# Attention layers of a graph network: stored one-hot tiles are loaded and widened in another order

## The edit

SyncE's `load` is cut in three. The turned one-hots and the destination scores of the next step are issued before it waits for `cut`; the flags and the plain one-hots of groups 0 and 1 stay behind `cut`; the plain ones of groups 2 and 3 follow the stores of the step. ScalarE used to widen all four groups of the next step in a row; it now widens groups 2 and 3 of its own step, around the node work, and then groups 0 and 1 of the next.

```diff
--- before.py
+++ after.py
@@ -1596,21 +1596,23 @@
             def _(sp):
                 times = Counts()
 
-                def load(st):
+                def load_scores(st):
+                    for s in range(RING):
+                        g0 = st * RING + s
+                        sp.wait_ge(er_done, g0 + RING + 1)
+                        sp.dma_start(oht[:, s, :, :].rearrange("p t e -> p (t e)"), hot_table[g0, :, TPG * WIN:2 * TPG * WIN]).then_inc(oht_in[s], 16)
+                        base = sp.value_load(n.base[0:1, g0:g0 + 1], min_val=0, max_val=NP - WIN)
+                        sp.dma_start(erw[:, g0 % (2 * RING), :], er_table[bass.ds(base, WIN), :]).then_inc(er_in[g0 % (2 * RING)], 16)
+
+                def load_flags(st):
                     sp.wait_ge(cut, st + 2)
                     sp.dma_start(flags[:, :, :].rearrange("q a e -> q (a e)"), flag_table[st * RING * H:(st + 1) * RING * H, :]).then_inc(flags_in, 16)
-                    for s in range(RING):
-                        g0 = st * RING + s
-                        base = sp.value_load(n.base[0:1, g0:g0 + 1], min_val=0, max_val=NP - WIN)
-                        sp.wait_ge(er_done, g0 + 1)
-                        sp.dma_start(erw[:, g0 % (2 * RING), :], er_table[bass.ds(base, WIN), :]).then_inc(er_in[g0 % (2 * RING)], 16)
-                        sp.wait_ge(er_done, g0 + RING + 1)
-                        sp.dma_start(oht[:, s, :, :].rearrange("p t e -> p (t e)"), hot_table[g0, :, TPG * WIN:2 * TPG * WIN]).then_inc(oht_in[s], 16)
-                    for s in range(RING):
-                        g0 = st * RING + s
-                        k = g0 % (2 * RING)
-                        sp.wait_ge(used[k], g0 // (2 * RING) + 1)
-                        sp.dma_start(ohb[:, k, :, :].rearrange("p t e -> p (t e)"), hot_table[g0, :, 0:TPG * WIN]).then_inc(ohb_in[k], 16)
+
+                def load_hot(st, s):
+                    g0 = st * RING + s
+                    k = g0 % (2 * RING)
+                    sp.wait_ge(used[k], g0 // (2 * RING) + 1)
+                    sp.dma_start(ohb[:, k, :, :].rearrange("p t e -> p (t e)"), hot_table[g0, :, 0:TPG * WIN]).then_inc(ohb_in[k], 16)
 
                 def store(kind, q):
                     if kind == "split":
@@ -1636,14 +1638,23 @@
                 for part in both:
                     with part.only(sp):
                         first, stop = part.first * 2, part.stop * 2
-                        load(first)
+                        load_scores(first)
+                        load_flags(first)
+                        for s in range(RING):
+                            load_hot(first, s)
                         for st in range(first, stop):
                             if st + 1 < stop:
-                                load(st + 1)
+                                load_scores(st + 1)
+                                load_flags(st + 1)
+                                load_hot(st + 1, 0)
+                                load_hot(st + 1, 1)
                             for c in now(chains, st // 2, st % 2, 1):
                                 store("late", c)
                             for t in now(splits, st // 2, st % 2):
                                 store("split", t)
+                            if st + 1 < stop:
+                                load_hot(st + 1, 2)
+                                load_hot(st + 1, 3)
                         for kind, q in redo if part.extra else tail:
                             store(kind, q)
                         if last:
@@ -1801,17 +1812,11 @@
             def _(act):
                 times = Counts()
 
-                def widen(i, p, new_tiles, chain):
-                    for s in range(RING):
-                        k = RING * p + s
-                        act.wait_ge(ohb_in[k], i * 16 + 16)
-                        act.wait_ge(used[k], i + 1)
-                        nc.scalar.copy(oh[:, k, :, :], ohb[:, k, :, :]).then_inc(hot[p], 1)
-                        if s == 0:
-                            for t in new_tiles:
-                                keep_quarter(t, 2)
-                            for c in chain:
-                                node("gate", c)
+                def widen(i, p, s):
+                    k = RING * p + s
+                    act.wait_ge(ohb_in[k], i * 16 + 16)
+                    act.wait_ge(used[k], i + 1)
+                    nc.scalar.copy(oh[:, k, :, :], ohb[:, k, :, :]).then_inc(hot[p], 1)
 
                 def step(i, p, first, final):
                     new_tiles, chain = now(tiles, i, p), now(chains, i, p)
@@ -1825,13 +1830,15 @@
                         node("fuse", c)
                     for t in new_tiles:
                         keep_quarter(t, 1)
-                    if final:
-                        for t in new_tiles:
-                            keep_quarter(t, 2)
-                        for c in chain:
-                            node("gate", c)
-                    else:
-                        widen(*after(i, p), new_tiles, chain)
+                    widen(i, p, 2)
+                    for t in new_tiles:
+                        keep_quarter(t, 2)
+                    for c in chain:
+                        node("gate", c)
+                    widen(i, p, 3)
+                    if not final:
+                        widen(*after(i, p), 0)
+                        widen(*after(i, p), 1)
                     for t in new_tiles:
                         keep_quarter(t, 3)
                         keep_scores(t)
@@ -1886,7 +1893,8 @@
                 act.sem_inc(fac_ready, 1)
                 for part in both:
                     with part.only(act):
-                        widen(part.first, 0, [], [])
+                        widen(part.first, 0, 0)
+                        widen(part.first, 0, 1)
                         steps(part, step, lambda i, p: None, node)
                         if not last:
                             for k in range(2):
```

## What the kernel has to compute

```python
N, D, H, L = 3125, 128, 4, 3
for l in range(L):
    ht = einsum('nd,rdo->nro', h, W_rel[l])            # 16 relations
    h_rel = segment_sum(ht[src, etype], dst, N) + h @ W_loop[l] + b_rel[l]
    z = (h @ W_gat[l]).reshape(n, H, DH)
    el, er = sum(z * attn_l[l], -1), sum(z * attn_r[l], -1)
    e = leaky_relu(el[src] + er[dst], 0.2)
    ex = exp(e - segment_max(e, dst, N)[dst])
    alpha = ex / segment_sum(ex, dst, N)[dst]
    h_gat = segment_sum(alpha[:, :, None] * z[src], dst, N)
    hc = concat([h_rel, h_gat + b_gat[l]], 1) @ W_fuse + b_fuse
    if l == 0:
        hc = hc * sigmoid(concat([hc, mean(temporal_weight)], 1) @ W_gate + b_gate)
    h = relu(hc)
return x + h
```

## Baseline

| | |
|---|---|
| median of 3 runs | 4311.2 us (4310.08 to 4318.41) |
| the profiled execution's own time | 4313.38 us |
| its span | 4311.6 us |
| busy: TensorE, VectorE, ScalarE, GpSimd | 2768.1, 2156.1, 854.9, 2794.4 us |
| attention layer 0, 2311 to 3010 us | 699 us; PE 510.42, DVE 405.63, ACT 248.45, POOL 397.80 busy; clock 0.83; DMA share 0.64 |
| attention layer 1, 3026 to 3705 us | 679 us; PE 492.65, DVE 402.35, ACT 190.16, POOL 403.67 busy; clock 0.85; DMA share 0.67 |
| attention layer 2, 3705 to 4270 us | 565 us; PE 384.69, DVE 362.44, ACT 89.57, POOL 406.04 busy; clock 0.76; DMA share 0.57 |

### Profiler output for the unedited kernel

One profiled execution on the slowest core, in us unless ns is written; L12 is line 12 of the kernel. 1 busy time (PEld: TensorE's weight loads), 2 busy tenths in 40 slices (PEclk: granted clock), 3 DMA queues, 4 the chain that ended last, 5 costly groups with the idle time before them and its releaser, 6 DMA issues. The chain is left out here.

```text
span 4311.6 us, 51725 instructions
## 1 busy us (share of the span) xinstructions
PE 2768.1 (64%) x15185; PEld 2207.4 (51%) x15185; DVE 2156.1 (50%) x5855; ACT 854.9 (20%) x1423; POOL 2794.4 (65%) x2930
## 2 busy tenths in 40 slices
PE   2556646666566666365664777777477778477776
PEld 2555544444444444243443656664466656267665
DVE  4233344444454554233344655664566666366666
ACT  1000002222101001011122233434122222211111
POOL 2777757777677775777764655661666665377774
PEclk7787778888778888566676888888688888777877
DMA  3222213333322221134445666674567766555553
GB/s 98 53 58 55 55 45 106 109 109 106 95 53 58 63 58 48 36 106 126 146 162 170 181 206 201 207 212 171 152 198 225 221 207 195 184 156 163 156 155 97
DMA packets 317281, 560.86 MB, mean 130 GB/s; under 512 B 122369, under 2 KB 222257, under 8 KB 307323
## 3 DMA queue, kind: packets, MB, share of 16 engines
q0 software_dynamic: 113152, 261.74, 23.7%
q1 hardware_dynamic: 174038, 161.75, 11.8%
q10 hardware_dynamic: 29764, 133.53, 8.3%
HBM read 359.59 MB, written 197.16 MB: 129 GB/s over the span
## 5 line engine op out<-in xcount | busy, mean ns | idle before, releaser
L1592 POOL DMA_INDIRECT att_g<-g_table,c_i x1248 | 1215.2, 974 | 804.0 <-issue 354.5
L663 POOL DMA_INDIRECT conv_g<-h_table,c_src x832 | 787.5, 947 | 298.7 <-issue 240.5
L698 PE MATMUL conv_sums<-conv_oh,conv_g 128*128 128x256 f32 x1664 | 550.4, 489 | 393.6 <-DMA conv_g<-h_table,c_src 365.7
L1667 PE MATMUL att_ps<-att_oh,att_g 128*128 128x128 f32 x2496 | 664.8, 355 | 2.0 <-DVE att_exd L1963 1.5
L698 PEld LDWEIGHTS conv_sums<-conv_oh,conv_g 128*128 128x128 f32 x1664 | 383.0, 241 | 529.8 <-DMA conv_g<-h_table,c_src 438.2
L1668 PE MATMUL att_ps<-att_oh,att_g 128*128 128x128 f32 x2496 | 577.5, 320 | 0.0
L663 POOL DMA_INDIRECT mean_g<-h_table,c_src x416 | 396.1, 952 | 173.7 <-issue 165.8
L1667 PEld LDWEIGHTS att_ps<-att_oh,att_g 128*128 128x128 f32 x2496 | 476.1, 236 | 52.6 <-issue 18.6
L663 POOL DMA_INDIRECT rel_g<-m_table,c_i x416 | 392.5, 944 | 165.6 <-issue 164.1
L1668 PEld LDWEIGHTS att_ps<-att_oh,att_g 128*128 128x128 f32 x2496 | 473.6, 236 | 0.0
L700 PE MATMUL mean_sums<-mean_oh,mean_g 128*128 128x128 f32 x832 | 223.4, 361 | 217.6 <-DMA mean_g<-h_table,c_src 207.2
(11 more groups left out here) (318 smaller groups left out, 4399.2 us busy)
## 6 DMA issues: line engine op xcount, KB each, us to landing
g_table<-att_st ACTq DMA_DIRECT2D x24, 2080.0 KB
g_table<-x ACTq DMA_DIRECT2D x24, 2080.0 KB
att_oht<-hot_table SPq DMA_DIRECT2D x312, 128.0 KB
att_ohb<-hot_table SPq DMA_DIRECT2D x312, 128.0 KB, 3.8
hot_table<-conv_hb ACTq DMA_DIRECT2D x104, 256.0 KB
g_table<-rel_st SPq DMA_DIRECT2D x12, 2080.0 KB
g_table<-acc SPq DMA_DIRECT2D x12, 2080.0 KB
att_g<-g_table,c_i POOLq DMA_INDIRECT x1248, 2.8
```

Source lines behind the costliest of these rows:

```text
L663: pool.indirect_dma_start(self.g[:, b, j, :], None, self.table, bass.IndirectOffsetOnAxis(ap=self.idx[:, t:t + 1], axis=0)).then_inc(part. ...
L698: ins = mm(self.ps[:, s, 0:2 * WIN], self.g[:, b, j, :], self.oh[:, k, j, :, :].rearrange("p a w -> p (a w)"), start=first, stop=last)
L1592: pool.indirect_dma_start(g[:, k, j, :], None, table, bass.IndirectOffsetOnAxis(ap=n.c_i16[:, t:t + 1], axis=0)).then_inc(part.got[k], 16)
L1667: nc.tensor.matmul(ps[:, s % SUMS, 0:WIN], g[:, k, j, 0:D], oh[:, k, j, :], start=j == 0, stop=j == TPG - 1, skip_group_check=True)
```

## A guess before measuring

GpSimd's gathers set the floor in the attention layers, with 233.3 us of buffer waits the most to gain. 158 us from layers 0 and 1 plus 5 from layer 2, about 163 us, gave 4148 us, range 4090 to 4230.

## Timing with the edit

The kernel now needs 4.6% less time.

| | before | after |
|---|---|---|
| median | 4310.64 us (4304.57 to 4318.41) | 4113.3 us (4103.93 to 4117.82) |
| ratio to before | | 0.9538, 95% interval 0.9515 to 0.9562 |
| attention layer 0, from its first gather to that of layer 1 | 725.2 us | 619.5 us |
| attention layer 1, likewise | 689.5 us | 618.2 us |
| attention layer 2, from its first gather to the end | 596.1 us | 572.5 us |

The kernel is 197 us faster. The profiled executions differ by 202.2 us, and by layers the gain is 105.7, 71.3 and 23.6 us; what is left over, 1.6 us, lies before the first gather (2300.84 us before, 2299.18 us after).

The account below looks back on a forecast made before the run.

Parts of the forecast that it names:

- the rival cause: In the experiments: ScalarE's waits for plain one-hots, 288.2 us in all, with node work behind them, held TensorE; no chance given.
- the wait for the scans: On SyncE's queue: next step's loads start only after the scans, so TensorE's look-up waits 108.8 and 100.6 us, layers 0 and 1.
- paced by the look-up's buffers: On the queue of the next step's loads: besides the scans, the look-up's buffers were said to pace it; no size given.
- GpSimd's buffer wait as the most that a faster TensorE can bring: In the attention layers: GpSimd waits 233.3 us for TensorE to free group buffers, the upper limit of the gain.
- Three quarters of the 210.6 us in layers 0 and 1, 158 us: In attention layers 0 and 1: 158 us of GpSimd's 210.6 us of buffer waits were expected to go.
- the discount: In layers 0 and 1: only three quarters of 210.6 us counted, for TensorE's other waits and a possibly lower clock.
- VectorE's scores would then end some of TensorE's waits: In layers 0 and 1: scores, scans and scaling would end some TensorE waits instead; no separate size given.
- Layer 2, taken at 5 us: In attention layer 2: already near its floor, it was expected to give little, say 5 us.
- A busier TensorE may be granted less clock: In layers 0 and 1: TensorE might be granted less than its clock of 0.83 to 0.85; no separate size given.
- ScalarE's earlier copies: In the attention steps: ScalarE does the same copies, mostly before they are needed, without standing for plain one-hots; no size given.
- a loss of 2 us a step by late ones: Late plain one-hots of groups 2 and 3 delay ScalarE's work 2 us in 50 steps: about 4410 us; slower had chance 0.04.

## Looking back

### Why the prediction was right

The forecast was 4148 us with a range of 4090 to 4230; measured were 4113.3 us.

**The cause.** Before, TensorE's look-up of the next step waited for loads that SyncE began only behind the scans (293.2 us of waits for turned one-hots, 184.2 us of its weight loads for the scores). TensorE so freed the gather buffers late, and GpSimd, whose gathers set the pace, stood still 233.3 us. With the turned one-hots and the scores issued ahead of the scans and nothing else changed, the kernel took 4103.48 us and GpSimd stood still 26.2 us; the rest of the change without them took 4313.87 us. That one reordering of loads is the whole of the 197 us. ScalarE, the rival cause, falls: with its widening reordered alone its wait for plain one-hots was halved and nothing was gained, and no wait of TensorE for a widened one-hot is listed before the change.

**What made the loads late.** The prediction named the wait for the scans and, beside it, a queue "paced by the look-up's buffers". The second reading was wrong: over the attention layers of the kernel before, SyncE waited 5.3 us for those buffers. What it left out is SyncE's own pace: one pair of a score load and a one-hot took 1.56 us where nothing held it up. With the small score loads alone moved ahead of the scans the kernel took 4171.93 us, so 139 us of the gain came while the one-hots still started behind the scans.

**GpSimd's buffer wait as the most that a faster TensorE can bring.** Right in the main: the wait follows the gain in every kernel. It fell by 192.6 us with the change, by 207.1 with the score loads alone, by 135.6 with only the small score loads ahead; the medians fell by 197, 207 and 139 us. Where the wait stayed (238.6 us), the time stayed. That the two agree so closely is in part chance. In the profiles of before and after, the wait gives 192.6 us; the idle time at the starts of the layers gives 16.8 more and the gathers' own time 10.0 more, and the gaps called "issue" take 17.4 back, because each of the 58 waits that vanished had an ordinary gap of 0.30 us in it. Together that is 202.0 of the 202.2 us between the two executions.

**Three quarters of the 210.6 us in layers 0 and 1, 158 us.** The mechanism was right and this term was too small: the waits there fell by 169.9 us, to 20.2 and 20.5 us, and the two layers became 177.0 us shorter. Part of the excess is the gap before layer 1's first gather, 88.0 us before and 72.3 after, where TensorE and ScalarE finish layer 0; the sum had no term for it. One reason for the discount, that VectorE's scores would then end some of TensorE's waits, did come about: TensorE's wait for them before it turns them rose from 45.2 to 213.7 us. But VectorE was itself waiting for the gathers (208.0 us), so this did not hold GpSimd.

**Layer 2, taken at 5 us.** Too small as well: it gave 23.6 us, near the 22.7 us that GpSimd waited there. A layer close to its floor still gave back all of its wait. The two terms together explain the miss: 177.0 + 23.6 = 200.6 us in the profiles against 163, where the medians differ by 197.

**A busier TensorE may be granted less clock.** This went the other way. The granted clock in the layers' windows rose:

```profile
2311.00:2902.00 591.00, 459.98 (x3232) 366.30 (x3233) 405.55 (x1191) 245.29 (x392) 395.40 (x407) 0.90 0.73 227
2918.00:3521.00 603.00, 461.64 (x3196) 367.43 (x3197) 401.77 (x1154) 186.84 (x328) 400.80 (x416) 0.88 0.73 228
```

These are windows of the kernel after (start and end, length, busy time and instructions of PE, PEld, DVE, ACT and POOL, then clock, DMA share and GB/s). The clock is 0.90 and 0.88, where it was 0.83 and 0.85, a mix with more of the time at 2.4 GHz and less at 1.2 GHz; in layer 2 it is 0.83 (3536 to 4070 us) against 0.76. TensorE had shorter stops and did the same matmuls, which kept it busy 460.0 and 461.6 us in layers 0 and 1 against 510.4 and 492.7. The discount for a falling clock was the other reason why the term came out small. The higher clock does not by itself end the wait: in two stretches of two steps each of the kernel before, 3323.1 to 3370.4 and 3421.7 to 3469.3 us, the clock was 0.93 and GpSimd still waited 7.0 and 7.1 us for TensorE, about 3.5 us a step, while layer 1 of the kernel after at 0.88 has 20.5 us in 26 steps, 0.8 us a step. How much of the gain rests on the higher clock was not isolated.

**ScalarE's earlier copies, or a loss of 2 us a step by late ones.** Neither showed. The new widening order halved ScalarE's wait for plain one-hots, alone, from 288.2 to 142.0 us and changed nothing in the time (ratio 1.0008, 0.9989 to 1.0027). The feared cost is there in small: in the kernel after TensorE's weight loads wait 15.2 us in 20 places for a widened one-hot, and with the score loads alone no such wait is listed. That kernel's median is 10 us lower than that of the full change, but the intervals overlap, so it is not shown that the new order costs anything.

**Why not more.** After the change GpSimd's issue is the limit. Its 1248 gathers are busy 1205 us with 372 us of gaps between them, 1577 us, and the starts of the layers leave it idle for another 199.4 us. With 234.8 us more work on GpSimd the kernel after became 164.1 us slower, and the kernel before only 48.5 us.

The Trainium skill, in "Perfetto Trace Analysis", section "DMA Instruction — SWDGE (GPSIMD)", says that the row of such a gather ends when its descriptors have been generated and not when the data has landed. The trace agrees as far as it goes: the rows have a median of 946 ns, and in the kernel before a gather landed 2.8 us after its issue (median). That the end of a row is the end of generating descriptors no run here shows.

### What to carry to other kernels

When an engine that issues at a steady rate sets the floor, its wait for buffers is the budget: here the fix of another engine's lateness was worth about what it took out of that wait (192.6 us of wait, 197 us of time), and ScalarE's wait was halved for nothing. Look at the place of small loads in an in-order queue, not only at the large ones: what a load waits for on the queue (a semaphore of a later event, a register load ahead of it) can delay everything behind it. Loads whose buffers were freed long ago belong ahead of the queue's next wait.

### What the hardware showed that was not expected

SyncE held the look-up back by its pace, not by its bytes. In the kernel before, two score loads in a row start 1.56 us apart (3514.26 and 3515.82), of which 0.34 and 0.43 us are the two issues; in the remaining 0.8 us SyncE loads a base index into a register. The load itself (`TENSOR_LOAD`, L1604) has a row of 0.27 us there, and the rest is four short rows of register work, 0.24 us, and the gaps between them. The Trainium skill, in "DMA: Bandwidth & Descriptors", section "Latency and other measured facts", gives a `tensor_load` a floor of about 600 ns. The rows here are shorter, 262 ns at the least and 270 ns in the median of 312, and the measurement decides. They can also be longer: two a little ahead of that pair took 0.86 and 1.39 us, the longest in the kernel 1.55 us.

An issue of a 128 KB load is not always short. Its median is 432 ns, but single ones took up to 5.2 us in the kernel after, and four in a row took 5.54 us in the kernel with the small loads alone ahead. What holds them, and the longer register loads, was not tested.
